# Taking the transposed form of three attention layers from transposes of the copied rows

### Which function is being tuned?

```python
def gat_layer(xf, src, dst, W, a_src, a_dst, b, heads, out_ch):
    h = (xf @ W).reshape(n, heads, out_ch)
    ...
    out = jax.ops.segment_sum(alpha[:, :, None] * h[src], dst, num_segments=n)
    return out.reshape(n, heads * out_ch) + b
h = jax.nn.relu(gat_layer(x, src, dst, W_in, a_src_in, a_dst_in, b_in, H, C))
for i in range(2):
    h = jax.nn.relu(gat_layer(h, src, dst, W_h[i], a_src_h[i], a_dst_h[i], b_h[i], H, C))
out = gat_layer(h, src, dst, W_out, a_src_out, a_dst_out, b_out, H, C)
```

### Which lines change?

In the three inner layers TensorE no longer computes the transposed form as a second product of the weights and the layer's input. It first makes the rows, waits until VectorE has copied them to SBUF, and transposes the 128 feature columns of that copy, four 128x128 transposes, into the bank that the second product wrote. The wait of layer l's rows product for the copy of layer l-1 goes, as the transposes already waited for it. The order of the semaphore's steps follows; VectorE's and ScalarE's programs stay as they are.

```diff
-        q_p = psteps("q_p", ("gT1", "h1a", "h1b", "t1", "gT2", "h2", "rA", "rB", "gT3", "h8", "r8", "h9", "r9",
-                             "h10", "r10", "r11"))
+        q_p = psteps("q_p", ("gT1", "h1a", "h1b", "t1", "gT2", "h2", "rA", "rB", "gT3", "r8", "h8", "r9", "h9",
+                             "r10", "h10", "r11"))
...
                     if l:
                         pe.wait_ge(q_a[b].sem, q_a[b].at(0, m, at))
+                    rows4(pair(4 * b + 2), hT, WX[:, l, 0:GW]).then_inc(q_p[b].sem, 1)
                     if l < 3:
-                        mm(PS[:, 4 * b + 1], WX[:, l, 0:D], hT).then_inc(q_p[b].sem, 1)
-                    if l:
-                        pe.wait_ge(q_v[b].sem, q_v[b].at(0, m, f"r{7 + l}"))
-                    rows4(pair(4 * b + 2), hT, WX[:, l, 0:GW]).then_inc(q_p[b].sem, 1)
+                        pe.wait_ge(q_v[b].sem, q_v[b].at(0, m, f"r{8 + l}"))
+                        turn4(PS[:, 4 * b + 1], PRO[b][(2, 3, 0)[l]][:, :, 0:D]).then_inc(q_p[b].sem, 1)
```

### Where does the old version spend its time?

The page is one execution under the profiler, slowest core; times in us unless marked ns, Lnnn a source line. Parts: engine busy times, 40 slices in busy tenths (PEclk is TensorE's granted clock), DMA queues, the critical chain, the costliest instruction groups (busy, mean ns, idle before and its releaser), DMA issues. The chain is left out here.

```text
span 7606.9 us, 131917 instructions
## 1 busy us (share of the span) xinstructions
PE 5046.7 (66%) x28287; PEld 3892.4 (51%) x28362; DVE 3859.1 (51%) x13753; ACT 3036.4 (40%) x7457; POOL 3647.0 (48%) x4925
## 2 busy tenths in 40 slices
PE   4777777777777987798778887766057056065067
PEld 3544545555555666666667666665046055055056
DVE  5555555555555457533656565776045054054076
ACT  3555555555554333343445555554013022022033
POOL 2333333333333555554545555333745745745756
PEclk9999999999999985699889999777579588588565
DMA  3444443343343346544653232333223223223233
GB/s 91 133 135 135 133 135 133 130 137 129 131 134 107 103 119 176 143 125 117 175 159 88 82 90 84 101 104 94 53 63 94 53 66 91 53 70 89 53 87 94
DMA packets 1077945, 815.46 MB, mean 107 GB/s; under 512 B 103820, under 2 KB 937170, under 8 KB 1077880
## 3 DMA queue, kind: packets, MB, share of 16 engines
q1 hardware_dynamic: 983800, 650.27, 28.4%
q0 software_dynamic: 94080, 164.48, 8.9%
HBM read 359.28 MB, written 459.01 MB: 108 GB/s over the span
## 5 line engine op out<-in xcount | busy, mean ns | idle before, releaser
L807 POOL DMA_INDIRECT M<-table,idx_slot x1372 | 1385.8, 1010 | 1304.7 <-DVE G L1196 494.4
L1367 PE MATMUL PS<-CR,LO 1*128 1x128 f32 (+3 forms) x4312 | 1069.2, 334 | 171.8 <-ACT CR L1663 163.6
L1367 PEld LDWEIGHTS PS<-CR,LO 1*128 1x128 f32 (+1 forms) x4312 | 777.4, 224 | 297.5 <-ACT CR L1663 190.6
L827 POOL DMA_INDIRECT G<-table,idx_all x784 | 744.3, 949 | 308.4 <-issue 237.9
L1663 ACT ACTIVATE CR<-PS 65x128 f32<-65x128 f32 (+2 forms) x1274 | 342.6, 269 | 1315.9 <-PE PS L1367 1196.4
L751 POOL DMA_INDIRECT M<-in_x,idx_slot x196 | 197.5, 1008 | 1089.3 <-ACT GN L1663 1037.7
L1364 PE MATMUL PS<-ident,ES 128*98 128x128 f32 x16 | 4.2, 419 | 1007.2 <-issue 1007.2
L1367 PE MATMUL PS<-G,S 128*128 (+2 forms) x2744 | 620.5, 312 | 11.4 <-issue 10.2
L1367 PEld LDWEIGHTS PS<-WX,G 128*128 128x128 f32 x3136 | 406.6, 198 | 332.2 <-DVE G L1081 233.1
L1367 PE MATMUL PS<-WX,G 128*128 128x130 f32 x3136 | 461.0, 292 | 109.9 <-DVE G L1081 96.6
L426 DVE COPY ES<-G 128x392 f32<-128x392 f32 x4 | 2.1, 528 | 1022.1 <-DMA G<-table,idx_all 1022.1
(11 more groups left out here) (300 smaller groups left out, 12063.5 us busy)
## 6 DMA issues: line engine op xcount, KB each, us to landing
table<-G SPq DMA_DIRECT2D x392, 260.0 KB
table<-G SPq DMA_DIRECT2D x392, 256.0 KB, 2.6
table<-RO SPq DMA_DIRECT2D x245, 256.0 KB
table<-RO SPq DMA_DIRECT2D x196, 260.0 KB
OWN<-table SPq DMA_DIRECT2D x196, 260.0 KB
XIN<-xrows SPq DMA_DIRECT2D x196, 256.0 KB
OWN<-table SPq DMA_DIRECT2D x147, 256.0 KB
xrows<-RB SPq DMA_DIRECT2D x147, 256.0 KB
```

Of the source, the lines that this page charges most:

```text
L807: g.indirect_dma_start(M[:, j, 0:w], None, table, bass.IndirectOffsetOnAxis(ap=idx_slot[:, at + j:at + j + 1], axis=0)).then_inc(gat[j].se ...
L827: g.indirect_dma_start(G[:, t, :], None, TAB[s], bass.IndirectOffsetOnAxis(ap=idx_all[:, t:t + 1], axis=0)).then_inc(gat[t % 4].sem, 16)
L1367: return nc.tensor.matmul(o, l, r, start=start, stop=stop)
```

### How long did it take before?

| what | value |
|---|---|
| time, median of 3 runs | 7617.97 us (7602.73 to 7634.59) |
| profiled execution's own time | 7608.74 us |
| span of its profile | 7606.9 us |
| TensorE matmul busy | 5046.7 us (66%) |
| TensorE weight load busy | 3892.4 us (51%) |
| VectorE busy | 3859.1 us (51%) |
| ScalarE busy | 3036.4 us (40%) |
| GpSimd busy | 3647.0 us (48%) |
| VectorE's copies of the attention rows (L1081) | 392, 699 ns each, 116.3 to 2376.3 us |

### Did it help?

Slower: a run takes 11.1% more time than it did.

The changed kernel takes 8459.23 us (median of 8 runs, 8435.7 to 8482.47) against 7619.94 us beside it: ratio 1.1105, 95% interval 1.1084 to 1.1127, some 840 us slower.

A forecast was written before the change was run, and what follows sets the result against it. The prediction took a ring of hand-overs between engines, not any engine's throughput, as the bound. About 360 us for the longer ring (3.7 us on each of 98 blocks) plus 75 us for the clock gave 8050 us, range 7920 to 8320.

The forecast's parts named there:

- Direction and mechanism: In the attention's inner layers: the replacement of the hidden second product stands in line behind VectorE's copy; slower, chance 0.94.
- the ring of rows product and copy: Per attention layer: TensorE's rows product (1.16 us), VectorE's copy freeing the banks (0.70) and hand-overs set the time, 1.95 us.
- The ring's size: Attention layer: rows product, copy, transposes, ReLU and four hand-overs in line, 3.35 us for 1.95; about 360 us over 98 blocks.
- The half microsecond credited for the first second-product: Start of each block: the second product no longer precedes the first rows product, saving about 1.0 us, of which half counted.
- longer low stretches: In the attention: TensorE pauses more, so its clock stays longer at the lower level; roughly 1.5 us a turn, 75 us.
- The other side: If TensorE's work sets the turn, 294 shorter transposes of 0.60 for 1.02 save 125 us: 7495 us; faster, chance 0.03.

### Why was the prediction right or wrong?

The main cause of the measured outcome: the transposed form was moved behind VectorE's copy, so that four engine hand-overs stand in line where two did, and TensorE then pauses twice in every layer, which brings its clock to the lower level through most of the attention (for 279 of 392 rows products, 21 before). The 11.05% split in two. With unused products in those pauses, which held the granted clock at 0.94 in place of 0.70, the kernel was 5.3% slower than before: that is the longer ring, about 400 us. The other 5.8 points, about 440 us, went with the clock.

- **Direction and mechanism: right.** The prediction said slower, because the second product had run beside the ring of rows product and copy while its replacement stands in it. With the old product put in the new place the kernel took 13.8% more than before, and the granted clock was 0.70 as with the transposes: the order costs, not the kind of operation.
- **The ring's size: right.** It forecast 3.35 us a layer for 1.95, and 3.7 us more on a block of 9.57, about 360 us in all. At the upper clock a layer measured 3.39 us and a block of the kernel with filled pauses 13.50 (+3.9); over the stage that kernel took 370 us more than the kernel before (3.77 for each of 98 blocks), by the ratio of the whole times 402. The half microsecond credited for the first second-product came to about 0.4 (three layers of 1.44 less the block's 3.93).
- **"TensorE will pause more in the attention, so I expect longer low stretches: roughly 1.5 us a turn, 75 us": this step failed.** The pauses and their direction were right; the term was mis-sized nearly six times over, as 440 us over 49 turns is 9 us a turn. The prediction let the low stretches that were there grow a little, and gave no working for the 1.5 us. But the attention's own pauses lower the clock and keep it low. In the changed kernel 45 of the 62 blocks that began at the upper level fell to the lower inside, and none of the 36 that began at the lower came back before their end; in the kernel before, 3 of 80 fell and the other 18 all came back. With the one long pause of a turn filled (2.21 us, ahead of the attention) the kernel was still 9.9% slower than before, and 54 of 60 blocks fell. At the lower level the rows product takes 0.94 us more and the transposes 0.45, and since both now stand in the ring, a layer takes 4.78 us for 3.39, a block 18.0 for 13.5. About 240 of the 440 us lie between the first and the last rows product of the blocks (13.58 us a block on the mean, 11.15 with the pauses filled); the rest lies outside. Sized so, the sum would have been 7618 + 360 + 440 = 8420 us; the range ended at 8320.
- **The other side.** The prediction gave a small chance to a kernel 125 us faster, from transposes shorter than the products, had TensorE's work set the turn. It did not: the kernel with filled pauses does more TensorE work than the change and is 5.2% faster by the ratios (1.0528 / 1.1105).

The Trainium skill, page "TensorE: Matmul & The Clock Gate", section "A second HAM failure mode: psum-queue depth-cycling", tells of a kernel that cycles through PSUM banks and in which TensorE's frequent short idles between groups of matmuls make the clock swing between its two levels. The trace agrees: there are pauses of 0.7 to 1.8 us around one pair of banks, and a granted clock of 0.70 on the mean with single blocks at 0.50 and 0.94.

### What carries over to other kernels?

Before an operation is moved to save an engine's work, ask where it stood: work beside a ring of hand-overs can be hidden, as the second product of 1.02 us was here in a layer of 1.95, and the same or less work inside the ring is paid in full, with a hand-over (about 0.05 us here) for each engine it passes. Then ask what the new pauses do to TensorE's clock: in a ring, its operations are paid at the level that the pauses leave, so price such a change at both levels. Filling the pauses with unused products is a quick way to tell the two costs apart.

### What was not expected of the hardware?

Pauses of 0.7 to 1.8 us, between bursts of TensorE work of 0.6 to 1.2 us, were enough for the clock to fall from the upper level to the lower in most blocks, also with the one longer pause of a turn filled (54 of 60); in the kernel before, whose attention has fewer pauses, it fell in 3 of 80. Unused products of about 0.6 us in each pause kept it up (1 of 84 fell), and made the kernel with more TensorE work about 5% faster. Why 17 of the changed kernel's 62 blocks that began at the upper level stayed there, no run shows.
